# A four-layer graph network on one Trainium2 core: first-layer messages stored as sorted rows, the second pass of the first layer loading them in order, and the third layer summing with a scan and writing with plain scatters

## The chip, the cores and the metric

The kernel runs on 1 core of one Trainium2 chip. The metric is device time in microseconds (us) of one execution, as the median of several runs. The engines are named as in the profile: PE (TensorE matmul), PEld (its weight load), DVE (VectorE), ACT (ScalarE), POOL (GpSimd), SP (SyncE). A queue of DMA instructions stands under the engine that issues it (SPq, ACTq, POOLq).

## The reference

The input is node features `x` of 64 columns (50 chunks of 2048 rows in the kernel), about 50,000 edges `src`, `dst`, and 32 features of each edge. Four layers follow one another, each on `h = relu(layernorm(x))`, with `x = x + layer(h)`:

```python
# layer 1 (PNA), twice: recv=dst, send=src ("s2d") and recv=src, send=dst ("d2s")
m   = concat(xt[recv], xt[send]) @ preW + preb
agg = concat(mean(m), min(m), max(m), std(m))      # over the edges of one recv node
out = concat(xt, agg, agg * amp, agg / amp) @ postW + postb
# layer 2 (GCN): segment_sum(norm * x[source], target) @ W
# layer 3
messages = concat(nf[n1], nf[n2], edge_features) @ fe_w.T + fe_b   # n1 = src, n2 = dst
factors  = softmax(leaky_relu(messages, 0.01), axis=1)             # 16 columns
sums     = segment_sum(factors, n1)
z        = concat(nf, sums) @ fh_w.T + fh_b
# layer 4: two GAT layers (segment softmax over dst)
```

## The kernel before

Edges are taken in `B` = 98 batches of `BS` = 512, as `TB` = 4 groups of 128 edges, one edge to a partition. The edge list is in dst order. Stages follow one another behind a barrier; within a stage each engine has a program of its own, in the order written, and semaphores tie them. There is no scheduler. The stages around the change, in order:

- `given_order`, `prepare_order` (order "a") and `norm_count_pass`: the order by dst with its flags (is this edge's node that of the edge before), counts and the columns `index_a`; layer norm of all nodes.
- `s2d_sort_pass`: for each batch, POOL gathers the two end rows of each edge (8 indirect DMAs, L1407), PE multiplies, DVE runs two scans along the 512 edges (running sum and running maximum, cut where the node changes), and POOL scatters the aggregates (4, L1414). Beside that it makes the messages of the other direction (`back`, stored to `msgs` in dst order by SP, L1459) and works out each edge's place in the order by src; POOL scatters rows of four integers there (`rows_b`, 4 per batch, L1422), four batches late.
- `prepare_order` (order "b"): reads `rows_b` three times (shifted by one row), makes flags, counts and `index_b`.
- `pna_pass` for d2s: POOL gathers each batch's messages from `msgs` through `index_b` (4 indirect DMAs, L697), PE transposes them (L757), ACT makes message, square, both signs and the penalty (L784 to L796), DVE scans (L824, L826), mean and variance pass between DVE and ACT (L830, L802, L834, L835, L804), PE makes three products (L765, L766), DVE combines them in 12 small operations (L846, L848, L850), POOL scatters (4, L705). Message, pair, penalty and product tiles are single.
- `pna_out_pass`, `sum_pass` (GCN, 4 gathers L1315 and 4 scatters L1322 for each batch), `gcn_out_pass` (50 chunks; writes `base2` and 32 columns `ends` of each node).
- `message_pass` (layer 3): 8 gathers of `ends` rows per batch in dst order (L1884), softmax on DVE and ACT, then a 128x512 comparison of keys for each of the four groups (L2006, L2011), a PE product with it (L1933) that sums the factors of equal src in the batch, and 4 scatters that add in memory (`compute_op=ALU.add`, L1873). Each batch's scatters wait for those of the batch before.
- `sums_out_pass`, `gat1_pass`, `gat2_pass` (layer 4).

Of the kernel before, what the change touches and what calls it, by code (L numbers as in the profile page):

```python
# [19 lines left out]
P = 128  # L20
D = 64
TB = 4
BS = TB * P
CJ = 16
# [9 lines left out]
DAW = D + 1  # L34
ZW = 2 * CJ * DAW // TB
# [614 lines left out]
def pna_pass(nc, S, K, side, table, index, gather_fields, end_field, flags, counts, aggregates, other=None):  # L650
# [3 lines left out]
    n = side.name  # L654
    per = len(gather_fields)
    with Stage(nc) as c:
        def sb(x, shape, dt=F32):
            return c.enter_context(nc.sbuf_tensor(f"{n}_{x}", shape, dt))

# [3 lines left out]
        def sem(x):  # L663
            return c.counter(f"{n}_{x}")

        ends = sb("ends", [P, TB, per, D])
        fl, pen = [sb(f"fl{u}", [P, 2, BS]) for u in range(2)], sb("pen", [P, BS])
        ht = sb("ht", [P, BS])
        msg, pair = sb("msg", [P, BS]), sb("pair", [P, BS])
        sums = sb("sums", [P, BS])  # L670
        tops, agg = ([sb(f"{x}{u}", [P, BS]) for u in range(2)] for x in ("tops", "agg"))
        square = sb("square", [P, BS])
        last_sum, last_top, sign = sb("last_sum", [P, 1]), sb("last_top", [P, 1]), sb("sign", [P, 1])
        back = sb("back", [P, TB, D])
        part = sb("part", [P, D])
        rows = sb("rows", [P, TB, DAW])
        p_t, p_m, p_b = ps("p_t", [P, BS]), ps("p_m", [P, BS]), ps("p_b", [P, TB, D])
        p_o = ps("p_o", [P, 2, 2, 256])

        gathered = [sem(f"gathered{k}") for k in range(TB)]  # L680
        flags_in = [sem(f"flags_in{u}") for u in range(2)]
        turned, scattered, ht_made, m_ready, x_made, b_ready, b_taken, \
            b_stored, pen_made, mean_made, square_made, var_made, std_made, out_ready, rows_made, own, init = (
                sem(x) for x in (
                    "turned", "scattered", "ht_made", "m_ready", "x_made",
                    "b_ready", "b_taken", "b_stored", "pen_made", "mean_made", "square_made",
                    "var_made", "std_made", "out_ready", "rows_made", "own", "init"))

        with nc.Block() as block:
            @block.gpsimd  # L690
            def _(pool):
                def gather(g):
                    for k in range(TB):
                        after(pool, turned, (g - 1) * TB + k + 1)
                        pool.nop(nofuse=True)
                        for j, f in enumerate(gather_fields):
                            pool.indirect_dma_start(  # L697
                                ends[:, k, j, :], None, table, slots_of(index, f, g, k)
                            ).then_inc(gathered[k], 16)

                def scatter(h):
                    for k in range(TB):
                        pool.wait_ge(rows_made, h * TB + k + 1)
                        pool.nop(nofuse=True)
                        pool.indirect_dma_start(aggregates, slots_of(index, end_field, h, k),  # L705
                                                rows[:, k, :], None, bounds_check=S.NP - 1, oob_is_err=False
                                                ).then_inc(scattered, 16)

                for g in range(S.B):
                    gather(g)  # L710
                    if g >= 2:
                        scatter(g - 2)
                scatter(S.B - 2)
                scatter(S.B - 1)
                for k in range(TB):
                    pool.wait_ge(gathered[k], 16 * per * S.B)
                pool.wait_ge(scattered, 16 * TB * S.B)

            @block.sync
            def _(sp):  # L720
                def body(g, u, m):
                    if not (isinstance(g, int) and g < 2):
                        sp.wait_ge(mean_made, g - 1)
                    sp.dma_start(fl[u][:, :, :], flags[0:2, bass.ds(g * BS, BS)].partition_broadcast(P)
                                 ).then_inc(flags_in[u], 16)
                    if other:
                        ready(sp, b_taken, g)
                        sp.dma_start(other[1][bass.ds(g * BS, BS), :].rearrange("(k p) f -> p k f", p=P),
                                     back[:, :, :]).then_inc(b_stored, 16)

                skewed(sp, S.B // 2, body, nothing)
                if other:
                    sp.wait_ge(b_stored, 16 * S.B)

            @block.tensor
            def _(pe):
                def messages(g, u, m):
                    if other:
                        before(pe, ht_made, g)
                        for k in range(TB):  # L740
                            ready(pe, gathered[k], g, 16 * per)
                            pe.transpose(p_t[:, k * P:(k + 1) * P], ends[:, k, :, :].rearrange("p a f -> p (a f)"),
                                         K.ident[:, :]).then_inc(turned, 1)
                        ready(pe, ht_made, g)
                        before(pe, x_made, g)
                        pe.matmul(p_m[:, :], side.pre[:, :], ht[:, :], start=True, stop=True).then_inc(m_ready, 1)
                        before(pe, b_taken, g)
                        for k in range(TB):
                            ins = pe.matmul(p_b[:, k, :], ht[:, k * P:(k + 1) * P], other[0].pre[:, 0:D],
                                            start=True, stop=True)  # L750
                        ins.then_inc(b_ready, 1)
                    else:
                        before(pe, x_made, g)
                        for k in range(TB):
                            ready(pe, gathered[k], g, 16 * per)
                            pe.nop(nofuse=True)
                            pe.transpose(p_m[0:D, k * P:(k + 1) * P], ends[:, k, 0, :], K.ident[:, :]  # L757
                                         ).then_inc(turned, 1)

                def products(g, u, m):  # L760
                    ready(pe, std_made, g)
                    before(pe, rows_made, g, TB)
                    for k in range(TB):
                        o = p_o[:, k // 2, k % 2, 0:NS]
                        pe.matmul(o, agg[u][:, k * P:(k + 1) * P], side.mean_std[:, :], start=True, stop=False)  # L765
                        pe.matmul(o, tops[u][:, k * P:(k + 1) * P], side.max_min[:, :], start=False, stop=True  # L766
                                  ).then_inc(out_ready, 1)
# [2783 lines left out]
```

## Time and profile before

| | us |
|---|---|
| median of 3 runs | 11714.21 (11702.63 to 11715.26) |
| the profiled execution's own time | 11707.38 |
| its span | 11705.6 |
| DVE busy / POOL busy / PE busy | 7451.7 / 6877.4 / 7377.2 |

Busy time is the sum of an engine's instructions. The stages have different limits, so these shares say little alone; the views by stage below carry the argument. An indirect DMA on POOL is busy while its descriptors are made, and its data moves later on the 16 DMA engines. "issue" as the cause of idle time means that the engine waited for nothing that the profile shows.

### The profile page before, as it was taken

How to read it: one execution, taken by the hardware profiler on the slowest of the kernel's cores; microseconds unless marked ns; L12 is line 12 of the kernel's file. 1: busy time of each engine (PE TensorE's matmuls, PEld its weight loads, DVE VectorE, ACT ScalarE, POOL GpSimd, SP SyncE). 2: the span in 40 equal slices, each digit the busy share in tenths (PEclk: the TensorE clock that was granted, in tenths of full speed). 3: DMA queues.
4: the chain of work that ended last, by engine and by line, in shares of the span. 5: the costliest groups of instructions: out<-in, count | busy, mean ns of one | idle time of the engine just before them, and what ended most of it. 6: DMA issues, size and time to landing. Idle time of an engine off the chain costs nothing. (4 is left out here: it accounts for less than half of the span.)

```text
span 11705.6 us, 129137 instructions
## 1 busy us (share of the span) xinstructions
PE 7377.2 (63%) x34406; PEld 5501.1 (47%) x34406; DVE 7451.7 (64%) x18794; ACT 3198.8 (27%) x5974; POOL 6877.4 (59%) x6374
## 2 busy tenths in 40 slices
PE   3556666664555575333465555557888888887776
PEld 2445555553444454222353222225666666665665
DVE  6978888886666685222694333335676777776665
ACT  0122222222333342000121000004776333332111
POOL 0067777775777403777206777772111777776777
PEclk8677777776666797555566666666777999996555
DMA  5333432222222384111342222222333223222222
GB/s 196 112 117 120 124 112 73 75 71 61 63 63 63 121 303 168 31 33 34 120 173 60 33 33 34 33 33 88 133 133 130 65 68 71 69 71 66 73 75 67
DMA packets 740797, 1043.53 MB, mean 89 GB/s; under 512 B 296013, under 2 KB 435324, under 8 KB 732885
## 3 DMA queue, kind: packets, MB, share of 16 engines
q1 hardware_dynamic: 431188, 598.10, 16.6%
q0 software_dynamic: 251408, 208.17, 8.9%
q10 hardware_dynamic: 57600, 230.22, 4.9%
q8 instruction: 259, 4.24, 0.2%
q14 instruction: 342, 2.79, 0.1%
HBM read 625.43 MB, written 436.10 MB: 91 GB/s over the span
## 5 line engine op out<-in xcount | busy, mean ns | idle before, releaser
L1512 PE MATMUL s2d_p_row<-s2d_at,s2d_hot_turned 128*128 128x208 f16 x3136 | 553.6, 366 | 772.0 <-DVE s2d_found L1676 771.4
L1407 POOL DMA_INDIRECT s2d_ends<-h,index_a x784 | 805.9, 1028 | 238.8 <-issue 238.8
L1884 POOL DMA_INDIRECT m_got<-ends,index_a x784 | 751.2, 958 | 238.8 <-issue 218.4
L1512 PEld LDWEIGHTS s2d_p_row<-s2d_at,s2d_hot_turned 128*128 128x128 f16 x3136 | 420.5, 140 | 879.6 <-issue 446.2
L1315 POOL DMA_INDIRECT gcn_got<-scaled,index_a x392 | 376.9, 961 | 678.1 <-POOLq L64 558.9
L1873 POOL DMA_INDIRECT base<-m_rows,m_target x392 | 656.9, 1676 | 124.2 <-issue 118.9
L1994 DVE TENSOR_TENSOR m_m<-m_p_m,m_got 128x64 f32<-128x64 f32 x98 | 22.0, 225 | 1035.1 <-DMA m_got<-ends,index_a 1035.1
L2301 POOL TENSOR_TENSOR v_hx<-v_x,weights_bias 128x1024 f32<-128x1024 f32 x50 | 119.7, 2395 | 931.1 <-DMA out_nodes<-v_ob 921.7
L1941 PE MATMUL m_p_o<-weights_sum_w,m_tot 16*128 16x64 f32 x784 | 187.1, 415 | 649.0 <-ACT m_tot L1968 649.0
L1933 PE MATMUL m_p_tot<-m_same,m_factors 128*16 128x512 f32 x784 | 563.3, 886 | 11.2 <-DVE m_factors L2026 10.3
L697 POOL DMA_INDIRECT d2s_ends<-msgs,index_b x392 | 456.8, 1165 | 164.5 <-issue 117.3
L1322 POOL DMA_INDIRECT gcn_delta<-gcn_rows,index_a x392 | 471.2, 1202 | 124.8 <-issue 119.6
L705 POOL DMA_INDIRECT agg_b<-d2s_rows,index_b x392 | 394.0, 1005 | 230.5 <-DVE d2s_rows L850 163.3
L1941 PEld LDWEIGHTS m_p_o<-weights_sum_w,m_tot 16*128 16x128 f32 x784 | 171.7, 318 | 742.0 <-issue 742.0
L1422 POOL DMA_INDIRECT rows_b<-keys_rows,s2d_rank x392 | 430.0, 1097 | 137.2 <-issue 111.3
L2561 POOL DMA_INDIRECT tx<-a_rows,index_a x392 | 422.3, 1077 | 142.2 <-issue 118.3
L1750 PE MATMUL gcn_p_t<-ident,gcn_got 128*64 128x128 f32 x392 | 153.7, 393 | 534.2 <-DMA gcn_got<-scaled,index_a 398.7
L2573 POOL DMA_INDIRECT a_pair<-hx,a_src_half x392 | 388.2, 990 | 150.8 <-issue 118.2
L3080 POOL DMA_INDIRECT b_got<-tx,index_a x392 | 389.5, 994 | 142.7 <-issue 118.9
L1414 POOL DMA_INDIRECT agg_a<-s2d_rows,index_a x392 | 401.7, 1025 | 119.5 <-issue 96.0
L1777 DVE TENSOR_TENSOR_SCAN gcn_sums<-gcn_fl,gcn_last,gcn_vals 64x512 f32<-64x512 f32 x98 | 125.1, 1277 | 543.7 <-ACT gcn_vals L1765 273.4
L3071 POOL DMA_INDIRECT out_nodes<-b_rows,index_a x392 | 400.6, 1022 | 119.5 <-issue 119.2
(515 smaller groups left out, 23593.2 us busy)
## 6 DMA issues: line engine op xcount, KB each, us to landing
hx<-v_hx ACTq DMA_DIRECT2D x50, 1152.0 KB
s2d_fl<-flags_a SPq DMA_DIRECT2D x98, 512.0 KB
d2s_fl<-flags_b SPq DMA_DIRECT2D x98, 512.0 KB
tx<-v_tx ACTq DMA_DIRECT2D x50, 528.0 KB, 2.7
agg_a<-zeros POOLq DMA_DIRECT2D x25, 1040.0 KB, 41.2
agg_b<-fill_b SPq DMA_DIRECT2D x25, 1040.0 KB
o_ga<-agg_a SPq DMA_DIRECT2D x50, 520.0 KB, 7.3
o_gb<-agg_b SPq DMA_DIRECT2D x50, 520.0 KB, 8.4
```

Source lines behind the costliest of these rows:

```text
L697: pool.indirect_dma_start(ends[:, k, j, :], None, table, slots_of(index, f, g, k)).then_inc(gathered[k], 16)
L705: pool.indirect_dma_start(aggregates, slots_of(index, end_field, h, k), rows[:, k, :], None, bounds_check=S.NP - 1, oob_is_err=False).then ...
L1322: pool.indirect_dma_start(self.target[0], slots_of(self.index, self.target[1], h, k), self.rows[:, k, :], None, bounds_check=S.NP - 1, oob ...
L1407: pool.indirect_dma_start(ends[g % NG][:, k, j, :], None, table, slots_of(index, j, g, k)).then_inc(gathered[g % NG][k], 16)
L1414: pool.indirect_dma_start(aggregates, slots_of(index, 2, h, k), rows[h % NR][:, k, :], None, bounds_check=S.NP - 1, oob_is_err=False).then ...
L1422: pool.indirect_dma_start(rows_out[:, :], bass.IndirectOffsetOnAxis(rank[h % NR][:, k:k + 1], 0), keys.rows[:, h, k, :], None).then_inc(pl ...
L1512: ins = pe.matmul(p_row[:, i, 0:S.HI], hot_turned[u][:, j, k * P:(k + 1) * P], at[u][:, w, j, :], start=(w == 0 and j == 0), stop=(w == 1 ...
L1873: pool.indirect_dma_start(node_rows, bass.IndirectOffsetOnAxis(target[h % NG][:, k:k + 1], 0), rows[h % 2][:, k, :], None, compute_op=ALU. ...
L1884: pool.indirect_dma_start(got[g % NG][:, k, j, :], None, ends, slots_of(index, 1 - j, g, k)).then_inc(gathered[g % NG], 16)
L1933: ins = pe.matmul(p_tot[0:MSG, :], factors[u][:, k, :], same[u][:, k, :], start=(k == 0), stop=(k == TB - 1))
L2561: pool.indirect_dma_start(tx, slots_of(index, 2, h, k), rows[h % NR][:, k, 0:NW2], None, bounds_check=S.NP - 1, oob_is_err=False).then_inc ...
L3071: pool.indirect_dma_start(out, slots_of(index, 2, h, k), rows[h % NR][:, k, :], None, bounds_check=S.NP - 1, oob_is_err=False).then_inc(sc ...
```

## The change

Five parts:

1. `s2d_sort_pass` scatters a row of 98 numbers (392 bytes: 64 of message, src, dst, 32 of edge features) for each edge into `msgs` at its place by src, where it scattered 16 bytes to `rows_b`. The linear store of `msgs` goes; a load of the edge features comes, in a ring of six `back` tiles; ACT makes two more copies of 128x4. A place now waits for `b_taken` and `attr_in` too.
2. `sorted_order` replaces `prepare_order` "b": it reads the keys out of the sorted rows, which it loads whole (four pieces of 98 partitions x 50,176 bytes, 19.7 MB), where 2.4 MB were loaded.
3. `d2s_pass` replaces `pna_pass`: SP loads messages in order (no gathers), tiles are in rings of 2 to 4, loops are written out, ACT scales two of the products (8 operations of 128x64), DVE combines with 3 operations of 128x256 in place of 12 of 128x64.
4. `gcn_out_pass` stores rows of 96 columns (32 of `ends`, 64 of `base2`), for which ACT copies 128x1024 once in a chunk.
5. `message_pass` goes in src order: indices from the sorted rows (`who`), 8 gathers of 384 bytes, one scan of 16x512 in place of the comparisons, and 4 plain scatters of (sum + node row), with index `index_b` that leaves out all but a node's last edge.

```diff
@@ s2d_sort_pass
 def place(h):
     pool.wait_ge(rank_made, h + 1)
+    pool.wait_ge(b_taken, h + 1)
+    pool.wait_ge(attr_in[h % NB], 16 * (h // NB + 1))
     pool.nop(nofuse=True)
     for k in range(TB):
-        pool.indirect_dma_start(rows_out[:, :], bass.IndirectOffsetOnAxis(rank[h % NR][:, k:k + 1], 0),
-                                keys.rows[:, h, k, :], None).then_inc(placed[h % NR], 16)
+        pool.indirect_dma_start(msgs, bass.IndirectOffsetOnAxis(rank[h % NR][:, k:k + 1], 0),
+                                back[h % NB][:, k, :], None).then_inc(placed[h % NR], 16)
@@ sorted_order (new), SP
+    for k in range(TB):
+        if k >= 2:
+            sp.wait_ge(keys_taken, k - 1)
+        sp.dma_start(piece[k % 2][:, :, :], by_batch[:, k * P:(k + 1) * P, :]).then_inc(loaded[k % 2], 16)
@@ d2s_pass (new), SP and ACT
+    sp.dma_start(got[r][:, :, :], table[where, 0:D].rearrange("(k p) f -> p k f", p=P)
+                 ).then_inc(loaded[r], 16)
...
+    def scaled(g):
+        u = g % 2
+        act.wait_ge(out_ready, g + 1)
+        if g >= 2:
+            act.wait_ge(rows_made, g - 1)
+        for j, by in enumerate((counts.amp, counts.ramp)):
+            for k in range(TB):
+                ins = act.activation(part[u][:, j, k, :], outs(u, j + 1)[:, k, :], ACT.Copy,
+                                     scale=by[:, g, k:k + 1])
+        ins.then_inc(part_made, 1)
...
+    for s in range(B + 2):
+        if 1 <= s <= B:
+            roots(s - 1)
+        if s >= 2:
+            scaled(s - 2)
+        if s + 2 < B:
+            take(s + 2)
+        if s < B:
+            squares(s)
+        if s + 2 < B:
+            take_pairs(s + 2)
@@ d2s_pass, DVE
+    for s in range(B + 2):
+        if s < B:
+            scans(s)
+        if s >= 2:
+            put(s - 2)
+        if s < B:
+            variance(s)
@@ gcn_out_pass, ACT
+    act.copy(row[u][:, :, 2 * MSG:ER], z[u][:, :, :]).then_inc(row_made, 1)
@@ message_pass, POOL
-    if h:
-        pool.wait_ge(scattered, 16 * TB * h)
-    pool.indirect_dma_start(node_rows, bass.IndirectOffsetOnAxis(target[h % NG][:, k:k + 1], 0),
-                            rows[h % 2][:, k, :], None, compute_op=ALU.add).then_inc(scattered, 16)
+    pool.indirect_dma_start(node_rows, bass.IndirectOffsetOnAxis(index[:, h, k:k + 1], 0),
+                            rows[h % NR][:, k, :], None, bounds_check=S.NP - 1, oob_is_err=False
+                            ).then_inc(scattered[h % NR], 16)
@@ message_pass, DVE
-    masks(s)
+    link(dve.tensor_tensor_scan(tot[u][:, :], fl[v][:, :], p_tot[u][0:MSG, :], last[:, 0:1],
+                                ALU.mult, ALU.add))
```

On ACT in the d2s stage, one batch of before (names ending in a digit are copies of a tile in a ring):

```order
L784 ACTIVATE d2s_msg<-d2s_p_m,d2s_bias 64x512
L790 ACTIVATE d2s_msg<-d2s_p_m,d2s_bias 64x512
L791 ACTIVATE d2s_pair<-d2s_p_m,d2s_bias 64x512
L792 ACTIVATE d2s_pair<-d2s_p_m,d2s_nbias 64x512
L796 ACTIVATE d2s_pen<-d2s_fl1 128x512
L802 ACTIVATE d2s_square<-d2s_agg1 64x512
L804 ACTIVATE d2s_agg1<-d2s_agg1 64x512
```

and one step of the changed kernel at the same place:

```order
L878 ACTIVATE d2s_agg1<-d2s_agg1 64x512
L887 ACTIVATE d2s_part0<-d2s_p_o0,counts_b1 128x64 x4
L887 ACTIVATE d2s_part0<-d2s_p_o0,counts_b2 128x64 x4
L860 ACTIVATE d2s_msg2<-d2s_p_m0,d2s_bias 64x512
L861 ACTIVATE d2s_msg2<-d2s_p_m0,d2s_bias 64x512
L873 ACTIVATE d2s_square<-d2s_agg0 64x512
L865 ACTIVATE d2s_pair2<-d2s_p_m0,d2s_bias 64x512
L866 ACTIVATE d2s_pair2<-d2s_p_m0,d2s_nbias 64x512
L869 ACTIVATE d2s_pen2<-d2s_fl2 128x512
```

The seven operations of one batch are now spread over four batches: root of s-1, scaling of s-2, messages of s+2, square of s.

On DVE in the layer-3 stage of the changed kernel, one step:

```order
L2079 TENSOR_TENSOR m_m<-m_p_m,m_got 128x64
L2080 TENSOR_TENSOR m_m<-m_m,m_got 128x64
L2081 SCALAR_TENSOR_TENSOR m_m<-m_m 128x64
L2083 TENSOR_REDUCE m_top<-m_m 128x4
L2084 TENSOR_TENSOR m_m<-m_m,m_top 128x64
L2114 TENSOR_TENSOR m_rows<-m_p_o,m_got 128x256
L2104 SCALAR_TENSOR_TENSOR m_tot<-m_fl,m_last,m_p_tot 16x512
L2106 COPY m_last<-m_tot 16x1
L2090 TENSOR_REDUCE m_total<-m_ex 128x4
L2091 RECIPROCAL m_total<-m_total 128x4
L2094 TENSOR_TENSOR m_factors<-m_ex,m_total 128x64
L2071 CAST m_who<-m_edge 128x8
```

The eight operations of 128x512 (L2006, L2011) are gone from it, and one scan (L2104) stands there, which reads one of its two inputs from PSUM (`m_p_tot`).

## Rows read from the trace of the kernel before

**Rows 1.** The page's first line: the span.

```profile
span 11705.6 us, 129137 instructions
```

**Rows 2.** Stretch: length, busy PE, PEld, DVE, ACT, POOL; clock; DMA share; GB/s.

```profile
2770.00:2782.00 12.00, 0.00 (x0) 0.00 (x0) 0.11 (x1) 1.28 (x1) 0.00 (x0) 0.50 0.62 201
4011.00:4545.00 534.00, 406.25 (x2576) 310.61 (x2576) 453.09 (x544) 220.56 (x393) 0.00 (x0) 0.97 0.83 293
...
626.00:2765.00 2139.00, 1331.57 (x7648) 1109.44 (x7646) 1733.87 (x5097) 540.68 (x882) 1638.08 (x1569) 0.76 0.33 96
2803.00:4006.00 1203.00, 619.28 (x1960) 505.32 (x1960) 758.29 (x1964) 453.01 (x687) 850.81 (x784) 0.64 0.20 62
...
5685.00:6205.00 520.00, 326.27 (x1175) 290.58 (x1175) 474.83 (x632) 117.37 (x195) 0.00 (x0) 0.66 0.46 167
6215.00:7990.00 1775.00, 1019.43 (x2744) 478.62 (x2744) 670.43 (x2259) 164.78 (x393) 1407.87 (x1176) 0.64 0.24 33
```

**Rows 3.** Groups on POOL, 700 to 2700 us: busy, mean ns, idle before.

```profile
L1407 POOL DMA_INDIRECT s2d_ends<-h,index_a x737 | 759.2, 1030 | 224.6 <-issue 224.6
L1422 POOL DMA_INDIRECT rows_b<-keys_rows,s2d_rank x373 | 409.5, 1098 | 113.7 <-issue 106.1 <-PE s2d_p_t L1476 7.6
```

**Rows 4.** Waits, longest first, in the d2s stage (2804 to 4006 us).

```profile
PE d2s_p_m L757 <- DMA d2s_ends<-msgs,index_b: 430.8, 290, 11.4
...
ACT d2s_msg L784 <- PE d2s_p_m L757: 252.9, 96, 11.5
DVE d2s_sums L824 <- ACT d2s_pen L796: 238.6, 96, 10.7
```

**Rows 5.** Groups in the d2s stage.

```profile
L705 POOL DMA_INDIRECT agg_b<-d2s_rows,index_b x392 | 394.0, 1005 | 230.5 <-DVE d2s_rows L850 163.3 <-issue 67.2
...
L848 DVE SCALAR_TENSOR_TENSOR d2s_part<-d2s_p_o,counts_b,d2s_part 128x64 f32<-128x64 f32 x392 | 111.1, 284 | 52.5 <-DVE d2s_part L846 10.7
L846 DVE SCALAR_TENSOR_TENSOR d2s_part<-d2s_p_o,counts_b,d2s_minus 128x64 f32<-128x64 f32 x392 | 110.5, 282 | 46.2 <-DVE d2s_rows L850 20.7
L850 DVE TENSOR_TENSOR d2s_rows<-d2s_p_o,d2s_part 128x64 f32<-128x64 f32 x392 | 88.1, 225 | 13.6
```

**Rows 6.** Small ACT operations elsewhere in the trace.

```profile
L3179 ACT COPY b_carry<-b_p_a 128x65 f32<-128x65 f32 x294 | 60.3, 205 | 301.8 <-PE b_p_a L3151 301.8
...
L2778 ACT ACTIVATE a_mv<-a_off 128x64 f32<-128x64 f32 x98 | 31.0, 317 | 154.2 <-DVE a_off L2844 154.2
```

**Rows 7.** Groups on POOL in the layer-3 stage.

```profile
L1884 POOL DMA_INDIRECT m_got<-ends,index_a x784 | 751.2, 958 | 238.8 <-issue 218.4 <-DMA base<-m_rows,m_target 20.4
L1873 POOL DMA_INDIRECT base<-m_rows,m_target x392 | 656.9, 1676 | 124.2 <-issue 118.9 <-ACT m_rows L1974 2.9 <-DVE m_target L2017 2.4
```

**Rows 8.** The GCN stage's scatters, and two instructions in order of time there.

```profile
L1322 POOL DMA_INDIRECT gcn_delta<-gcn_rows,index_a x392 | 471.2, 1202 | 124.8 <-issue 119.6 <-DVE gcn_rows L1787 5.2
...
5000.77 1.28 DVE L1777 TENSOR_TENSOR_SCAN gcn_sums<-gcn_fl,gcn_last,gcn_vals 64x512 f32<-64x512 f32 x1 [5.51 <-issue]
5001.26 1.58 POOL L1322 DMA_INDIRECT gcn_delta<-gcn_rows,index_a  x1 [0.30 <-issue]
```

**Rows 9.** In order of time, s2d stage: DVE reads one input from PSUM.

```profile
1604.25 0.37 DVE L1676 CUSTOM_DVE_ANT_0 s2d_junk<-s2d_hot_hi,s2d_p_row 128x208 f32<-128x208 f16 x1
1604.42 0.94 POOL L1407 DMA_INDIRECT s2d_ends<-h,index_a  x1 [0.31 <-issue]
```

**Rows 10.** In order of time: first load of order b, first use after all three.

```profile
2770.26 0.34 SPq L423 DMA_DIRECT2D order_b_cur<-rows_b  x1
...
2781.89 0.61 DVE L437 CAST order_b_key<-order_b_cur 98x512 f32<-98x512 int32 x1 [34.15 <-DMA order_b_nxt<-rows_b]
```

**Rows 11.** Groups in `gcn_out_pass`.

```profile
L1103 ACT COPY e_t_t<-e_t_p 128x512 f32<-128x512 f32 x98 | 56.0, 586 | 140.0 <-PE e_t_p L1095 135.4 <-DVE e_ends L2134 4.6
L925 ACT ACTIVATE e_norm_sq<-e_norm_off 128x1024 f32<-128x1024 f32 x48 | 50.8, 1057 | 184.5 <-DVE e_norm_off L903 184.5
L2134 DVE TENSOR_TENSOR e_ends<-e_p_z,weights_msg_b 128x256 f32<-128x256 f32 x98 | 40.6, 414 | 0.0
```

More of the change, by code:

```diff
@@ L656, in pna_pass, with d2s_pass @@
+def d2s_pass(nc, S, K, side, table, index, flags, counts, aggregates):
+    n = "d2s"
+    B, NG, NM, NR = S.B, 4, 3, 4
     with Stage(nc) as c:
@@ L658, in sb, with many, two @@
             return c.enter_context(nc.sbuf_tensor(f"{n}_{x}", shape, dt))
+        def many(x, shape, count):
+            return [sb(f"{x}{u}", shape) for u in range(count)]
+        def two(x, shape):
+            return many(x, shape, 2)
         def ps(x, shape):
@@ L674, in pna_pass @@
[L674 to L687, printed above, removed]
+        got = [sb(f"got{r}", [P, TB, D]) for r in range(NG)]
@@ new lines, in d2s_pass @@
+        fl, pen = many("fl", [P, 2, BS], NM), many("pen", [P, BS], NM)
+        msg, pair = many("msg", [P, BS], NM), many("pair", [P, BS], NM)
+        sums, tops, agg = sb("sums", [P, BS]), two("tops", [P, BS]), two("agg", [P, BS])
+        square = sb("square", [P, BS])
+        last_sum, last_top = sb("last_sum", [P, 1]), sb("last_top", [P, 1])
+        part = two("part", [P, 2, TB, D])
+        rows = [sb(f"rows{r}", [P, TB, DAW]) for r in range(NR)]
+        p_m = [ps(f"p_m{u}", [P, BS]) for u in range(2)]
@@ L691, in _ @@
             def _(pool):
-                def gather(g):
+                for h in range(B):
+                    pool.wait_ge(rows_made, h + 1)
+                    pool.nop(nofuse=True)
                     for k in range(TB):
[L694 to L699, printed above, removed]
@@ L719, in _ @@
+                for r in range(NR):
+                    pool.wait_ge(scattered[r], 16 * TB * len(range(r, B, NR)))
             @block.sync
             def _(sp):
[L721 to L729, printed above, removed]
@@ L735, in _ @@
             @block.tensor
             def _(pe):
[L737 to L758, printed above, removed]
@@ L1889, in _ @@
                     scatter(h)
-                pool.wait_ge(scattered, 16 * TB * B)
+                for r in range(NR):
+                    pool.wait_ge(scattered[r], 16 * TB * len(range(r, B, NR)))
             @block.sync
@@ L1984, in _ @@
+                    act.activation(ex[u][:, :, :], msg[u][:, :, :], ACT.Exp).then_inc(ex_made, 1)
+                for g in range(2):
+                    copy_edges(g)
+                for s in range(B):
+                    if s + 2 < B:
+                        copy_edges(s + 2)
+                    exps(s)
             @block.vector
```

623 lines of the change are left out of this document (340 added, 283 removed).

## The prediction

> **What bounds the kernel now.** I read the stages first, each over its own stretch. The profiled execution took 11707.4 us by its own time, 11705.6 by its span [rows 1]; the median of the three runs is 6.8 us higher. The busy time by stretch [rows 2] gives, for 98 batches each, 21.8 us a batch in the s2d stage (2139 us), 12.3 in the d2s stage (1203 us) and 18.1 in layer 3 (1775 us). The reader is to see that no engine is busy all the time in the d2s stretch: of 12.28 us a batch PE works 6.32, DVE 7.74, ACT 4.62, POOL 8.68. In layer 3 POOL works 1408 of 1775 us, in the s2d stage 1638 of 2139.
>
> Then the groups on POOL. In the s2d stage POOL does 16 indirect DMAs a batch; one is 1.044 us busy (1638.08 over 1569) and 0.305 us pass before each for nothing but issue (224.6 over 737), with no wait worth speaking of [rows 2, 3]. 16 x 1.349 = 21.6, against 21.8 measured: this stage is POOL's. In layer 3 the same sum is 8 x (0.958 + 0.305) + 4 x (1.676 + 0.316) = 18.07, against 18.11 [rows 7]: also POOL's alone. The waits of the d2s stage [rows 4] tell another story: PE waits for the gathers (430.8 us), ACT for PE's transposes (252.9), DVE for ACT's penalty (238.6). That is one chain through four engines with single buffers, and nobody's work fills it.
>
> **Part 1, rows scattered in the s2d stage.** The number of POOL's indirect DMAs stays 16. What differs is the width, 392 bytes for 16. The trace shows that POOL's time doesn't follow the width: 128-byte gathers take 0.958 us [rows 7], 256-byte ones 1.030, and the 16-byte scatter 1.098 [rows 3], which is the dearest of them. I take 0. The two new waits of POOL (`b_taken`, `attr_in`) are for a batch four turns, some 87 us, old. Were they late, gathers, places and scatters behind them in POOL's row would all be. ACT's two 128x4 copies, at most 0.2 us each (a 128x65 copy takes 0.205 [rows 6]), fall on an engine busy 541 of 2139 us [rows 2], and the linear store that goes pays for the load that comes. Bounds: a gain of 10 us if the queues are lighter; a loss if the wide scattered rows cost like the dearest indirect DMA in the trace, 1.676 us [rows 7]: 392 x (1.676 - 1.098) = 227 us.
>
> A rule speaks against this part. The Trainium skill, "DMA: Bandwidth & Descriptors", section Specifications, says that transfers under 512 bytes are done by reading, modifying and writing, and miss line rate. By it the rows of 392 bytes would be no worse than those of 16 or 256 bytes, which are under it too; by the rule as by the rows above this term is 0, but it makes the loss above thinkable, as the data is 24 times as much.
>
> **Part 2, order b.** From the first load to its first use 11.6 us pass [rows 10] for 2.41 MB. Now 50,176 rows of 392 bytes are loaded, 19.67 MB. That stretch moved 201 GB/s, start and end included; the long stream of `pna_out_pass` 293 GB/s [rows 2]. So between 67 and 98 us. A load of 75 us behaves more like the long stream, so I take 75. Its price is 75 - 11.6 = +63 us, with +55 to +100 as bounds. All engines wait for it, nothing covers it. The casts and scans after it are about the same.
>
> The Trainium skill, "DMA: Bandwidth & Descriptors", section "Why a DMA increments its semaphore by 16 and not by 1", says how many DMA engines one transfer is spread over: the largest number up to 16 that divides its slowest dimension, here 14 for 98 partitions. With 293 GB/s at a share of 0.83 as 16 engines' rate, 14 of them would give 309 GB/s and 64 us, 11 us less than I take; no row shows 14.
>
> **Part 3, the d2s stage.** Per step, from the stretch's busy times [rows 2] and the groups [rows 5, 6, 11]:
> - ACT keeps its 4.62 us and gets 8 operations of 128x64. The nearest rows are a 128x65 copy of PSUM at 0.205 us and a 128x64 activation at 0.317 [rows 6]. I take 0.27, between them, as the scale read for each partition makes it more than the plain copy. 4.62 + 8 x 0.27 = 6.8; with some 0.03 us between instructions 7.2. Bounds 6.5 and 7.5.
> - DVE loses (111.1 + 110.5 + 88.1) / 98 = 3.16 us [rows 5] and gets three operations of 128x256 at 0.414 [rows 11], 1.24: 7.74 - 3.16 + 1.24 = 5.8, about 6.2 with the gaps.
> - PE keeps 6.32, at a granted clock of 0.64, that is mostly the 1.2 GHz level.
> - POOL has four scatters, 4 x (1.005 + 0.305) = 5.2 [rows 5], and what DVE's scans hold up (below), at most 1.7 more.
>
> So ACT is the longest row, and the question is whether the chain lets it run. In a step ACT does root of s-1, scaling of s-2, messages of s+2, square of s, pairs of s+2. Setting DVE's three parts beside it: scans end at about 3.5 us, where ACT reaches the square at about 4.3; the square is done at 5.0 and the variance at 6.2, before ACT's next root at 7.2. PE's products start behind the root and end some 5 us later, before ACT wants them a step on. Messages come from SP four batches ahead. Each wait has a microsecond or more of room, so the period is ACT's: 98 x 7.2 + 20 for the first load and the two steps at the end = 726 us, against 1203: **-477**. Bounds: 6.6 (-535) to 9.0 (-300).
>
> **Part 4, `gcn_out_pass`.** ACT's copy costs as much as its 128x1024 square, 1.057 us; ACT waits 1.4 us before each of its two copies a chunk for PE, 2.8 in all, and DVE is busy 475 of 520 us [rows 2, 11]. The copy lies in ACT's wait. Without cover it would be 50 x 1.06 = 53 us. 26 MB more are written at a DMA share of 0.46. I take 0, bounds 0 and +20. The layer norm stage loses four column operations of DVE, each at most the 0.61 us of a cast of 98x512 [rows 10]: -2.
>
> **Part 5, layer 3.** POOL keeps 8 gathers and 4 scatters a batch. The adding scatter at 1.676 becomes a plain one. In the d2s stage that takes 1.005 and 0.305 between [rows 5]: 8 x 1.263 + 4 x 1.31 = 15.34. DVE's step falls to a dozen small operations and one scan, far below; PE loses the 128x512 products. So POOL keeps the bound.
>
> What could hold POOL up is DVE's scan. In the GCN stage an indirect DMA that starts during a scan ends 0.8 us after the scan's end: 1.58 us [rows 8] where 1.005 is usual, and so the mean of that group is 1.202. But that scan reads both inputs from SBUF. A DVE operation that reads one from PSUM doesn't do it: beside it POOL's DMA took 0.94 [rows 9]. The new scan reads `m_p_tot` in PSUM. The bound upward, with the GCN group's mean and gaps, is 8 x 1.263 + 4 x 1.52 = 16.2. I take 15.4: (18.11 - 15.4) x 98 = **-266**, bounds -187 and -285.
>
> The Trainium skill, "Advanced Engine Details and Errata", section Mode Summary, says that VectorE's second SBUF port is shared with GpSimd, and that the modes with two ports want source and destination in SBUF. By that rule too a scan out of PSUM leaves POOL alone; the trace agrees (0.94 against 1.58).
>
> **The sum.** 11707.4 + 63 - 477 - 266 - 2 = 11025, against the profiled execution; 6.8 more for the median: **11032 us**, 5.8% less.
>
> **Rivals.**
> - *As above* (0.60): 10950 to 11110.
> - *The scan holds POOL up* (0.15): a layer-3 batch takes 16.2; 79 us more, 11110. For it: the GCN group; against: the 0.94 beside a PSUM reader [rows 9].
> - *The chain still rules the d2s stage* (0.15). If square, variance and root don't interleave as laid out, or flags (512 KB a batch, ring of three) come late, a step takes 9 us: 98 x 1.8 = 176 more, 11210. For it: before, ACT and DVE waited for one another [rows 4]; against: the room computed above.
> - *The wide rows back up POOL's queue* (0.10), the one on the other side. In the s2d stage each place at 1.676 costs 227: 11260. It decides the sign when a place costs 682 / 392 = 1.74 us more than now, 2.84 us: then the time is 11714 or above. Nothing in the trace comes near it; of the 0.10 I give 0.03 to slower and 0.01 to no change.
>
> A difference of less than 0.2% can't be told from none here. Faster 0.96, same 0.01, slower 0.03. The range 10940 to 11230 takes in the first three cases nearly whole, and leaves out most of the fourth and the good luck beyond all bounds.
>
> **What would show each step.** In the profile after: the d2s stage at 726 us (660 to 900), with ACT over 90% busy and its waits small; layer 3 at 1510 us with its scatters at 1.0 us and POOL's idle time all issue; the load of order b at 75 us; the s2d stage at 2139 with its places at 1.1 us; `gcn_out_pass` at 520. The prediction is wrong if ACT waits for DVE in the d2s stage, if the places lengthen, or if POOL waits in layer 3 for rows or indices.

## The result: 10928 us, 6.6% less

The changed kernel takes 10927.8 us (median of 4 runs, 10910.5 to 10940.8), the kernel before 11708.4 us in runs beside it (11702.1 to 11715.3). The ratio is 0.9336, 95% interval 0.9322 to 0.935. The prediction had the direction, the mechanism and the two stages that give the gain, but its 11032 us are 104 us too many, and the time lies 12 us below the low end of its range, 10940. The profiled execution took 10932.7 us.

First the span and the busy times by stretch, in the order and with the columns of [rows 1, 2]: s2d, load of order b, d2s, `pna_out_pass`, `gcn_out_pass`, layer 3.

```profile
span 10931.1 us, 123161 instructions
```

```profile
624.00:2768.00 2144.00, 1330.06 (x7647) 1106.18 (x7645) 1735.05 (x5096) 559.22 (x1078) 1640.58 (x1568) 0.76 0.34 102
2773.00:2855.00 82.00, 0.00 (x0) 0.00 (x0) 0.94 (x5) 1.28 (x1) 0.00 (x0) 0.50 0.81 239
2876.00:3518.00 642.00, 394.75 (x1960) 359.83 (x1960) 574.40 (x1080) 600.07 (x1471) 422.09 (x392) 0.86 0.43 117
3520.00:4060.00 540.00, 406.30 (x2584) 310.16 (x2584) 458.58 (x550) 223.07 (x398) 0.00 (x0) 0.97 0.82 292
5178.00:5720.00 542.00, 333.13 (x1200) 296.32 (x1200) 490.07 (x650) 168.11 (x250) 0.00 (x0) 0.66 0.57 213
5727.00:7230.00 1503.00, 561.59 (x2351) 426.50 (x2348) 360.74 (x1175) 82.62 (x197) 1136.57 (x1176) 0.50 0.17 39
```

In the d2s stretch ACT is now busy 93% of the time and DVE 89%, in the place of 38% and 63% [rows 2]; POOL, which had 8.68 us of work a batch, has 4.31. In layer 3 the granted clock is 0.50, the 1.2 GHz level, in the place of 0.64, and PE, DVE and ACT do less; POOL alone decides there.

The stretches above leave out what lies between them. Counted from the first load or gather of each stage to that of the next, in us:

| stage | before | after | difference | forecast |
|---|---|---|---|---|
| s2d | 2143.7 | 2149.7 | +6.0 | 0 |
| order b | 32.7 | 103.4 | +70.7 | +63 |
| d2s | 1208.5 | 643.2 | -565.3 | -477 |
| `gcn_out_pass` | 549.2 | 554.9 | +5.7 | 0 |
| layer 3 | 1776.4 | 1505.4 | -271.0 | -266 |
| all others | 5995.1 | 5974.5 | -20.6 | -2 |
| span | 11705.6 | 10931.1 | -774.5 | -682 |

Stages are read from one profiled execution of each kernel. The last row but one is mostly layer 4's first stage (1600.7 to 1584.0 us), which the change doesn't touch; in the kernels below, which leave it alone too, it takes 1582 to 1596 us, so I read nothing into it.

The groups of the d2s stage, which answer to [rows 5] (busy us, mean ns | idle before, releaser), and its longest waits, which answer to [rows 4]:

```profile
L806 POOL DMA_INDIRECT agg_b<-d2s_rows,index_b x392 | 422.1, 1077 | 325.5 <-DVE d2s_rows L941 229.0 <-issue 96.6
L842 PE MATMUL d2s_p_o<-d2s_mean_std,d2s_agg 128*128 128x192 f32 x784 | 240.2, 394 | 221.9 <-ACT d2s_agg L878 221.9
L887 ACT ACTIVATE d2s_part<-d2s_p_o,counts_b 128x64 f32<-128x64 f32 x784 | 170.9, 329 | 5.9 <-PE d2s_p_o L843 3.5
L918 DVE TENSOR_TENSOR_SCAN d2s_sums<-d2s_fl,d2s_last_sum,d2s_msg 128x512 f32<-128x512 f32 x98 | 125.8, 1284 | 18.5 <-ACT d2s_pen L869 13.2 <-PE d2s_p_o L843 2.4
```

```profile
POOL agg_b L806 <- DVE d2s_rows L941: 229.0, 95, 141.6
PE d2s_p_o L842 <- ACT d2s_agg L878: 221.9, 89, 5.3
...
DVE d2s_sums L918 <- ACT d2s_pen L869: 13.2, 9, 6.9
```

The waits of PE for gathers, of ACT for PE and of DVE for ACT, 239 to 431 us each before, are gone. POOL waits for DVE and PE for ACT, and both may: each has time to spare. The two engines that wait for next to nothing, ACT and DVE, are the two that are full. One step of ACT, in order of time:

```profile
3203.65 0.63 ACT L878 ACTIVATE d2s_agg<-d2s_agg 64x512 f32<-64x512 f32 x1
3204.30 1.74 ACT L887 ACTIVATE d2s_part<-d2s_p_o,counts_b 128x64 f32<-128x64 f32 x8
3205.88 0.69 ACT L860 ACTIVATE d2s_msg<-d2s_p_m,d2s_bias 64x512 f32<-64x512 f32 x1
3206.59 0.68 ACT L861 ACTIVATE d2s_msg<-d2s_p_m,d2s_bias 64x512 f32<-64x512 f32 x1
3207.17 0.61 ACT L873 ACTIVATE d2s_square<-d2s_agg 64x512 f32<-64x512 f32 x1
3207.81 0.68 ACT L865 ACTIVATE d2s_pair<-d2s_p_m,d2s_bias 64x512 f32<-64x512 f32 x1
3208.51 0.68 ACT L866 ACTIVATE d2s_pair<-d2s_p_m,d2s_nbias 64x512 f32<-64x512 f32 x1
3209.21 0.63 ACT L869 ACTIVATE d2s_pen<-d2s_fl 128x512 f32<-128x512 f32 x1
3209.86 0.63 ACT L878 ACTIVATE d2s_agg<-d2s_agg 64x512 f32<-64x512 f32 x1
```

From root to root (the root is L878, the square root that makes the deviation) 6.21 us. Read the group of eight scalings against its neighbours: recorded at 329 ns each they would fill 8 x 0.329 = 2.63 us, yet the row gives 1.74 us for all eight, and the next operation starts 1.58 us after the first. Their records overlap; what one costs the engine is 1.58 / 8 = 0.20 us. The larger operations don't overlap so: each starts 0.02 us after the record before it ends, the square alone 0.10 before. DVE's step, from scan to scan, is nearly as long:

```profile
3203.46 1.28 DVE L918 TENSOR_TENSOR_SCAN d2s_sums<-d2s_fl,d2s_last_sum,d2s_msg 128x512 f32<-128x512 f32 x1
...
3209.57 1.28 DVE L918 TENSOR_TENSOR_SCAN d2s_sums<-d2s_fl,d2s_last_sum,d2s_msg 128x512 f32<-128x512 f32 x1
```

That is 6.11 us. Then the groups on POOL, which answer to [rows 3, 7] and to the first row of [rows 8]:

```profile
L1971 POOL DMA_INDIRECT m_got<-ends,m_who x784 | 745.4, 951 | 802.4 <-DVE m_who L2071 563.8
L1496 POOL DMA_INDIRECT s2d_ends<-h,index_a x784 | 815.9, 1041 | 239.1 <-issue 237.0
L1412 POOL DMA_INDIRECT gcn_delta<-gcn_rows,index_a x392 | 471.6, 1203 | 126.2 <-issue 119.8
L1513 POOL DMA_INDIRECT msgs<-s2d_back,s2d_rank x392 | 427.4, 1090 | 139.7 <-issue 119.3
L1959 POOL DMA_INDIRECT base<-m_rows,index_b x392 | 391.2, 998 | 119.4 <-issue 119.4
```

(Of the 802.4 us of idle time before `m_got`, 563.8 go by before layer 3 begins, while POOL has no work in `gcn_out_pass`.) The places of 392 bytes take 1090 ns, those of 16 bytes took 1098: the width cost POOL nothing here. Layer 3's plain scatters take 998 ns for 1676. Last the load of order b [rows 10], now in four pieces:

```profile
2773.44 43.69 SPq L685 DMA_DIRECT2D order_b_piece<-msgs  x4
...
2795.75 0.28 DVE L707 COPY order_b_key<-order_b_piece 98x128 f32<-98x128 f32 x1 [22.14 <-DMA order_b_piece<-msgs]
...
2857.88 0.28 DVE L707 COPY order_b_key<-order_b_piece 98x128 f32<-98x128 f32 x1 [17.14 <-DMA order_b_piece<-msgs]
```

From the first issue to the last piece 84.4 us, 233 GB/s for 19.67 MB.

### The profile page after: what moved, and what is told of

It is laid out like the page before. It is cut to its first block and busy times, and to the rows that moved or that the text cites. A ratio compares the mean times of both kernels' runs of the same rounds, so it can differ in the third digit from the quotient of the medians.

```text
span 10931.1 us, 123161 instructions
## 1 busy us (share of the span) xinstructions
PE 6678.0 (61%) x34010; PEld 5289.4 (48%) x34010; DVE 6955.7 (64%) x16828; ACT 3330.2 (30%) x6808; POOL 6157.2 (56%) x5978
## 5 line engine op out<-in xcount | busy, mean ns | idle before, releaser
L1971 POOL DMA_INDIRECT m_got<-ends,m_who x784 | 745.4, 951 | 802.4 <-DVE m_who L2071 563.8
L2008 PE MATMUL m_p_m<-weights_edge_w,m_at 32*128 32x16 f32 x784 | 181.8, 368 | 840.7 <-DVE m_m L2084 839.4
L806 POOL DMA_INDIRECT agg_b<-d2s_rows,index_b x392 | 422.1, 1077 | 325.5 <-DVE d2s_rows L941 229.0
L2008 PEld LDWEIGHTS m_p_m<-weights_edge_w,m_at 32*128 32x128 f32 x784 | 174.1, 323 | 885.1 <-issue 882.8
L1513 POOL DMA_INDIRECT msgs<-s2d_back,s2d_rank x392 | 427.4, 1090 | 139.7 <-issue 119.3
L2434 PEld LDWEIGHTS v_p_o<-weights_conv,v_g 128*128 128x128 f32 x3200 | 442.4, 225 | 64.5 <-issue 64.5
L1959 POOL DMA_INDIRECT base<-m_rows,index_b x392 | 391.2, 998 | 119.4 <-issue 119.4
L2667 POOL DMA_INDIRECT a_dst<-hx,index_a x392 | 386.4, 986 | 119.5 <-issue 118.8
```

What stands on the lines that cost most here:

```text
L806: pool.indirect_dma_start(aggregates, bass.IndirectOffsetOnAxis(index[:, h, k:k + 1], 0), rows[h % NR][:, k, :], None, bounds_check=S.NP - ...
L1513: pool.indirect_dma_start(msgs, bass.IndirectOffsetOnAxis(rank[h % NR][:, k:k + 1], 0), back[h % NB][:, k, :], None).then_inc(placed[h % N ...
L1959: pool.indirect_dma_start(node_rows, bass.IndirectOffsetOnAxis(index[:, h, k:k + 1], 0), rows[h % NR][:, k, :], None, bounds_check=S.NP - ...
L1971: pool.indirect_dma_start(got[r][:, k, j, :], None, ends, bass.IndirectOffsetOnAxis(who[r][:, k, j:j + 1], 0)).then_inc(gathered[r], 16)
L2434: ins = pe.matmul(p_o[q][:, i * NW2:(i + 1) * NW2], g[f][q][v][:, i * P:(i + 1) * P], W.conv2[:, f, :], start=(f == 0), stop=(f == HALVES ...
L2667: pool.indirect_dma_start(dst[g % NG][:, k, :], None, hx, slots_of(index, 0, g, k)).then_inc(gathered[g % NG][k], 16)
```

## Experiments

All kernels are the changed one with the edit shown. "Stage" is counted as in the table.

### What sets the d2s step

**Half of the scalings.**

```
-                    for j, by in enumerate((counts.amp, counts.ramp)):
+                    for j, by in enumerate((counts.amp,)):
```

> The d2s stage with 4 of ACT's 8 scalings (the other scaler's part of the output is left out, the first is added twice). The stage took 643 us, 6.2 a batch. Theory A: a 128x64 scaling costs ACT 0.2 us from start to start, and ACT (6.2) and DVE (6.1) are both full; then ACT falls to 5.4, DVE stays, and the stage gains only about 10 us: 633. Rival R: ACT alone is the bound and DVE has room: 0.8 us a batch, 565.

Measured: stage 636.2 us, near the 633 of theory A; the rival, 565, is excluded. ACT is relieved of 0.8 us a step and DVE's row sets the step instead; ACT now waits.

```profile
ACT d2s_square L873 <- DVE d2s_agg L924: 62.1, 96, 1.9
```

**Twice the scalings**, eight more into a tile that nobody reads.

```
+                    for to in (spare, part):
                         for j, by in enumerate((counts.amp, counts.ramp)):
```

> The same output, but ACT does 16 scalings of 128x64 a batch, eight of them into a spare tile. This measures the price of one. Theory A: 0.2 us each, ACT 7.8 us a batch, stage 643 + 155 = 798 us. By the price in the prediction (0.27 busy and 0.03 between) it would be 643 + 235 = 878 us. If DVE were the bound and ACT had room, less than 798.

Measured: stage 795.3 us, 152.1 more, or 152.1 / 784 = 0.194 us for each scaling, which agrees with the step above and not with the 0.329 of its record:

```profile
3205.99 1.74 ACT L888 ACTIVATE d2s_spare<-d2s_p_o,counts_b 128x64 f32<-128x64 f32 x8
3207.57 1.80 ACT L888 ACTIVATE d2s_part<-d2s_p_o,counts_b 128x64 f32<-128x64 f32 x8
3209.14 0.73 ACT L860 ACTIVATE d2s_msg<-d2s_p_m,d2s_bias 64x512 f32<-64x512 f32 x1
```

**No constant on DVE.**

```
-                    dve.tensor_tensor(rows[r][:, :, 0:D], rows[r][:, :, 0:D],
-                                      side.minus0[:, :].unsqueeze(1).to_broadcast([P, TB, D]), ALU.add)
```

> DVE leaves out the addition of the constant (one 128x256 operation of three, 0.45 us a batch; this part of the output is missing). Theory A: ACT keeps 6.2, so the stage stays at 635 to 643 us. Rival D: DVE alone is the bound: 44 us less, 600.

Measured: stage 642.0 us. DVE alone made lighter gives nothing, as ACT alone gave 7 us.

**Both edits at once.**

> Four scalings and the constant's addition left out together (both parts of the output missing). Theory A: DVE at 5.65 is now the longer row, ACT 5.4: 50 us less, 593. Rival R (ACT alone): 565. Rival D (DVE alone): 600, as without the constant.

Measured: stage 594.0 us, 49 less. Two engines are full together: each hides what the other is relieved of.

**The gathers back on POOL.** The rows are gathered in order from a written list, in the changed kernel's buffers.

```
-                    sp.dma_start(got[r][:, :, :], table[where, 0:D].rearrange("(k p) f -> p k f", p=P))
+                        for k in range(TB):
+                            pool.indirect_dma_start(got[g % NG][:, k, :], None, table,
+                                                    bass.IndirectOffsetOnAxis(order[:, g, k:k + 1], 0))
```

> Only the ordered load is undone in the d2s stage: POOL gathers the same rows with four indirect DMAs a batch (indices in order), ring of four, scatters four batches late; all else as changed. If POOL's count is the point: 8 x (about 1.0 + 0.305) and two scans that hold it up, 0.6 to 0.9 us each, make 11.6 to 12.2 us a batch, stage 1150 to 1210 us, where before was 1209: then the buffers and the reordering alone bring nearly nothing. If the buffers are the point, POOL stays near 10.5 and the stage at 1030 us.

Measured: stage 1192.6 us, kernel 11497.8. With eight indirect DMAs a batch on POOL, deeper buffers and moved scalings bring 16 us of the 565; the ordered load by SP then brings the other 549. The split holds in this order only: no run has the ordered load with the single buffers of before. Nor does POOL's own row fill the stage: its two groups are busy 830.6 us and 209.2 go to issue, 10.6 us a batch, and 141 more go to waits for DVE's rows. The stage is as long as expected, but two scans that hold POOL up are not the whole of it. The waits are those of [rows 4] again:

```profile
PE d2s_p_m L842 <- DMA d2s_got<-msgs,d2s_order: 564.4, 87, 8.1
ACT d2s_msg L870 <- PE d2s_p_m L842: 490.4, 88, 7.3
```

### Layer 3

**The scatter adds again** (`compute_op=ALU.add` on the changed kernel's scatters).

> Layer 3 as changed, but with scatters that add in memory (the node row is then added twice, so this part of the output differs). Stage 1505 us now. If the adding is what was saved, 4 x (1.676 - 0.998) = 2.7 us a batch, 266 us: 1771. If it was the wait for the previous batch's scatters or the DVE and PE work, it stays near 1505.

Measured: layer 3 takes 1739.3 us, 234 of the 271 given back.

```profile
L1959 POOL DMA_INDIRECT base<-m_rows,index_b x369 | 584.2, 1583 | 112.5 <-issue 112.5
```

That is 32 us short of the expected 1771: the adding scatter takes 1.583 us here (369 of the 392 are recorded) and took 1.676 before, and 392 x 0.093 = 36 us, the size of the 37 that stay. Why it is shorter here no run shows.

**The scan's input from SBUF.** ACT copies the turned factors out of PSUM and the scan reads the copy.

```
+                    act.copy(ft[u][:, :], p_tot[u][0:MSG, :]).then_inc(ft_made, 1)
-  ... fl[v][:, :], p_tot[u][0:MSG, :], last[:, 0:1], ...
+  ... fl[v][:, :], ft[u][:, :], last[:, 0:1], ...
```

> Layer 3 as changed, but ACT copies the turned factors to SBUF and the scan reads both inputs there. Theory of the prediction: a scan that reads SBUF alone holds up one indirect DMA of POOL a batch, by 0.6 to 0.9 us when it is hit: stage 1505 + 60 to 90. Rival: scans of 16 partitions don't hold POOL up: 1505.

Measured: 1512.3 us, 7 more. The expectation of 60 to 90 missed. **The scan run twice**, first with its input in PSUM (a second result that nobody reads), then with it in SBUF:

> Layer 3 as changed, with the scan done twice in a row (2.6 us on DVE, longer than POOL's 1.29 us from one indirect DMA to the next), both reading the turned factors from PSUM. If a scan that reads PSUM doesn't hold up POOL, the stage stays at 1505 us. Rival: any scan holds it up, then one DMA a batch ends 0.6 us or more late: 1565 and up.

> The same with both scans reading SBUF alone. One scan fell between two of POOL's DMAs and cost nothing (1512 us); two in a row can't. If scans out of SBUF hold up POOL as in the GCN stage, at least one DMA a batch is 0.8 us or more late: stage 1512 + 70 to 130. Rival: 16 partitions are too few to hold it up: 1512.

Measured: 1507.6 us from PSUM, as expected without a hold-up; 1514.2 us from SBUF, where 70 to 130 more were expected: a miss again. The scatters of the two, PSUM first, then SBUF:

```profile
L1960 POOL DMA_INDIRECT base<-m_rows,index_b x392 | 391.2, 998 | 121.8 <-issue 118.8 <-DVE m_rows L2119 2.9
```

```profile
L1961 POOL DMA_INDIRECT base<-m_rows,index_b x392 | 396.2, 1011 | 121.1 <-issue 119.4 <-DVE m_rows L2130 1.7
```

One scatter a batch starts while a scan runs. Beside scans from PSUM that one takes 0.98 us (0.98 to 1.00 in all 93), beside scans from SBUF 1.03 us on average (92 of them, most at 0.98 to 1.09, two at 1.50 and 1.54). So there is something with SBUF, 0.05 us a batch, and nothing with PSUM. It isn't what happens in the GCN stage of before, where the one scatter a batch that starts during the scan takes 1.80 us on average and the others 1.00. That scan has 64 partitions and this one 16; whether that is the reason no run here shows.

### The load of order b

**The keys alone.** Of each row of 392 bytes only the 4-byte key is loaded.

```
-                    sp.dma_start(piece[k % 2][:, :, :], by_batch[:, k * P:(k + 1) * P, :])
+                    sp.dma_start(key[:, k * P:(k + 1) * P].unsqueeze(2), by_batch[:, k * P:(k + 1) * P, D:D + 1])
```

> Order b loads only the 50,176 keys, 4 bytes each, straight from the rows, in place of 19.7 MB. No row of the trace shows such a load. If the bytes set the time, it takes some 15 us and the stage 103 us falls to 35. If the number of pieces sets it, at 9 ns a piece and engine over 14 engines, 32 us and up, stage 50 to 60; if a short read costs as much as a row of 392 bytes, no gain: 103.

Measured: the stage takes 50.4 us for 103.4, as in the second case. The same kernel timed beside the one before:

> The kernel with the keys alone loaded, as in the look before, now timed beside the kernel before. That look gave 10878.35 us, 49 to 54 us under the changed kernel, and its stage of order b was 50.4 us against 103.4. If that stage is all that moved, the median is 10870 to 10890 us and the ratio to the kernel before 0.928 to 0.931; if the look was a lucky one, the median is the changed kernel's 10928 us, 0.9336.

Measured: 10862.4 us (5 runs, 10857.4 to 10871.4), ratio 0.9288, interval 0.9275 to 0.9301; the ratio is as expected, the median 8 us below the expected band; the kernel before was 12.6 us quicker on this chip as well (11695.8 us). Its load:

```profile
2765.24 22.74 SPq L682 DMA_DIRECT2D order_b_key<-msgs  x4
...
2797.22 0.69 DVE L705 TENSOR_TENSOR order_b_same<-order_b_key 98x511 f32<-98x511 f32 x1 [31.80 <-DMA order_b_key<-msgs]
```

50,176 pieces of 4 bytes arrive in 32.0 us where the whole rows took 84.4: 1% of the bytes, 38% of the time.

**The load over 112 partitions.** The same 19.67 MB in four pieces of 112 x 43,904 bytes, in the place of 98 partitions (the keys are loaded behind them, which is not counted).

> The same 19.7 MB are loaded, as four pieces of 112 partitions x 43,904 bytes instead of 98 x 50,176, and then the keys alone (32 us) are loaded behind them and used. If a load over 98 partitions is spread over 14 DMA engines only, and one over 112 over all 16, the pieces take 84 x 14/16 = 74 us instead of 84, first issue to the keys' issue. If memory sets the rate, 84 still.

Measured: 80.7 us from the first piece's issue (2770.41) to the keys' (2851.09). 74 was expected if the number of DMA engines that a transfer is spread over (14 or 16) sets the rate, 84 if not. The run lies between, nearer to the second. A stretch inside each load, 98 partitions first, tells more (the last two numbers are the busy share of the 16 DMA engines and GB/s):

```profile
2798.00:2815.00 17.00, 0.00 (x0) 0.00 (x0) 0.00 (x0) 0.00 (x0) 0.00 (x0) 0.50 0.88 248
```

```profile
2790.00:2810.00 20.00, 0.00 (x0) 0.00 (x0) 0.00 (x0) 0.00 (x0) 0.00 (x0) 0.50 1.04 261
```

In three such stretches with 98 partitions the share is 0.83 to 0.88 and the rate 248 GB/s; in three with 112 it is 0.99 to 1.04 at 250 to 261. 14 busy engines of 16 would be 0.875. So the shares fit 14 engines and 16, but the rate rises far less than their number; what sets it no run shows.

### A version that beats both, and what stood in its way

**Lighter on both full engines.** The keys alone; SP loads each row twice side by side, so that ACT makes both halves of the pair tile in one 128x512 operation; PE adds the constant with a matmul of one row, in the place of DVE.

```
+                        pe.matmul(o[:, 0:D], K.ones[0:1, 0:P], side.minus0[0:1, :], start=False, stop=False)
-                    act.activation(pair[v][0:D, :], p_m[u][0:D, :], ACT.Identity, bias=side.bias[0:D, 0:1])
-                    act.activation(pair[v][D:P, :], p_m[u][0:D, :], ACT.Identity, bias=side.nbias[:, 0:1], scale=-1.0)
+                    act.activation(pair[v][:, :], p_m[u][:, :], ACT.Identity, bias=side.sbias[:, 0:1],
+                                   scale=sign[:, 0:1])
```

> A version that may beat both: order b loads the keys alone, and in the d2s stage both engines' rows are shortened at once: SP loads each row twice, so that one ACT operation of 128x512 (0.78 us) makes both signs instead of two (1.36), and PE adds the constant, so that DVE drops one 128x256 operation. ACT 5.6, DVE 5.65 a batch: stage 590 us instead of 643, order b 50 instead of 103, together 106 us less than the changed kernel, about 10825. Rival: PE, which gets four more products a batch, becomes the bound if its clock is granted at the 1.2 GHz level (7.5 us a batch): stage 750.

Measured: 11210.9 us, ratio 0.9577, interval 0.9564 to 0.959. The d2s stage takes 974.0 us for an expected 590; the rival with PE as the bound had 750. The two edits apart:

> The lighter kernel without its constant matmul: the keys alone, SyncE loads each row twice, TensorE turns 128 columns, and ScalarE makes both halves of the pair tile in one operation; VectorE adds the constant as in the changed kernel. If the constant matmul is what made the lighter kernel slow, the second sums take 630 to 645 us (VectorE's 6.11 us a batch) with TensorE mostly at 2.4 GHz. If the doubled load and the wide transposes pulled the clock down to 1.2 GHz, TensorE needs 4 x (0.80 + 0.80) + 0.86 = 7.2 us a batch and the stage takes about 710 us. The kernel takes 10875 or 10945 us.

> The keys alone, and the constant added on TensorE by a matmul of one row and 64 columns a place, with the loads, the transposes and ScalarE's pair operations as in the changed kernel. In the lighter kernel TensorE was busy throughout at 1.2 GHz: 4 x (0.78 + 0.61 + 0.80) + 0.86 = 9.6 us a batch. If the constant matmul did that alone, the stage takes 930 to 970 us here too and the kernel about 11190 us. If it takes both edits to fill TensorE, the clock stays at 2.4 GHz, a batch needs TensorE for about 5 us, ScalarE's 6.1 us rule, and the stage takes 600 to 640 us.

Measured: sign only 635.3 us, as expected; the constant's matmul only 974.7, 5 above its band of 930 to 970. All of it is the matmul. A stretch of 300 us inside the stage, of the sign only and then of the matmul only:

```profile
3000.00:3300.00 300.00, 204.41 (x980) 191.43 (x980) 285.12 (x539) 269.35 (x685) 236.74 (x196) 0.84 0.58 146
```

```profile
3000.00:3300.00 300.00, 300.00 (x874) 222.84 (x873) 168.62 (x312) 193.83 (x468) 130.19 (x125) 0.50 0.27 81
```

PE busy 300 of 300 us at a granted clock of 0.50, the 1.2 GHz level: PE has become the bound, with 9.6 us a batch. The next pair changes one thing: the matmul has the identity as weights and the constant in all 128 rows, with the same sum as result.

```
-                        pe.matmul(o[:, 0:D], K.ones[0:1, 0:P], side.minus0[0:1, :], start=False, stop=False)
+                        pe.matmul(o[:, 0:D], K.ident[:, :], side.minus0[:, :], start=False, stop=False)
```

> As the constant on TensorE, but its matmul has the identity as weights and the constant in all 128 rows, so that the same 64 columns are fed with 128 rows and not with one. With one row the granted clock stood at 0.50 from the stage's first step to its last, at a TensorE that was busy all the time, and a step took 9.6 us. If the single-row matmuls keep the clock down, it rises here to 0.8 or more, TensorE needs 5.0 to 5.5 us a batch, ScalarE's 6.1 us rule, and the stage takes 600 to 640 us, the kernel about 10860 us. If it is the third matmul as such that fills TensorE before the clock can rise, the stage stays at 960 to 990 us and the kernel at 11195 us.

> The lighter kernel with the constant's matmul in 128 rows: keys alone, rows loaded twice, one operation for both halves of the pair tile, no constant on VectorE. If the single-row matmuls kept the clock down, ScalarE and VectorE rule again with 5.6 to 5.8 us each a batch: the stage takes 590 us (580 to 620) and the kernel 10815 us (10800 to 10850), ratio 0.925. If the third matmul as such did it, 974 and 11211 us, 0.958, as in the lighter kernel.

Measured, for the constant alone on PE: stage 645.7 us, 6 above the expected band, for 974.7 with one row.

```profile
3000.00:3300.00 300.00, 230.66 (x1352) 215.38 (x1351) 260.50 (x482) 294.00 (x723) 209.95 (x194) 0.90 0.46 123
```

ACT is full again (294 us), and the clock stands at 0.90. For the whole version: 10819.5 us (5 runs, 10815.6 to 10831.2), ratio 0.9244, interval 0.9231 to 0.9256; its stage takes 591.1 us, with the whole kernel a further 108 us below the changed one, 53 from order b and 52 from d2s. Its d2s stretch:

```profile
2825.00:3405.00 580.00, 422.52 (x2740) 392.40 (x2740) 531.04 (x980) 542.45 (x1373) 426.55 (x392) 0.97 0.60 151
```

## Why the prediction was wrong by 104 us, step by step

- **The d2s stage, -477 for -565: the step that failed.** That ACT's row sets the step and that the chain lets it run is right: ACT is full, DVE nearly so, and taking work from ACT or adding it moves the stage by what is taken or added, until DVE's 6.11 us come next. The term that was mis-sized is ACT's: "8 x 0.27 = 6.8; with some 0.03 us between instructions 7.2". Two parts of it were too large. A scaling costs 0.194 us, not 0.27, so eight take 1.55 to 1.58 us, not 2.16. And the gaps, 0.4 us in the sum, come to some 0.03 us in all: six of 0.02 us between the larger operations, less the 0.10 by which the square starts early, and none at the scalings. 4.60 + 1.58 + 0.03 = 6.21 is the step that the trace shows. Of the one microsecond too much, 98 steps make 98 us; the stage's ends, where I took 20 us, take about 35; so 83 us on the stretch, 88 on the stage, which is 5 us longer than the stretch before the change. My lower bound of 6.5 was too high because of the gaps: with the copy of 0.205 us and none of them it would have been 4.62 + 8 x 0.205 = 6.26.
- The trace of before could have told me. In `pna_out_pass` two copies of one kind stand as one row:

```profile
4030.73 1.05 ACT L1103 COPY o_t_t<-o_t_p 128x512 f32<-128x512 f32 x2
```

  Such a copy is recorded at 0.586 us [rows 11]; two take 1.05, so the second starts 0.46 us behind the first. The end of a record need not be when the engine takes the next instruction.
- **DVE 5.8 to 6.2 us**: 6.11. **POOL 5.2 to 6.9 us**: 4 x (1.077 + 0.305) = 5.5. Right.
- **PE "keeps 6.32"**: it took 4.03, as the granted clock rose from 0.64 to 0.86. It cost nothing, as PE isn't the bound here; the one-row matmul shows how it is when the clock doesn't rise.
- **Order b, +63 for +71.** The load took 84.4 us, inside the bounds of 67 and 98, not the 75 chosen nearer to the long stream: this step was too small by 8 us on the stage. The rule by which I set 64 us beside it, from the Trainium skill, "DMA: Bandwidth & Descriptors", section "Why a DMA increments its semaphore by 16 and not by 1", was farther off still. The busy share in the load, 0.83 to 0.88, fits its 14 engines; but the long stream moved 293 GB/s at a share of 0.83 [rows 2] and this load 248, so what failed in that estimate is the rate of one engine, not the number.
- **Layer 3, -266 for -271.** A batch takes 15.36 us where 15.4 was forecast; scatters at 998 ns, gathers at 951, POOL's gaps within the stage all issue. The rival in which the scan holds POOL up didn't come: of the changed kernel's scatters the 90 that start during a scan take 0.98 us. By the runs above it would have been small, 7 to 9 us on the stage, with SBUF inputs too. The row that the prediction leaned on [rows 9] was thin: a gather beside operations of 0.37 us, where the scan takes 1.26.
- **s2d, 0 for +6; `gcn_out_pass`, 0 for +6; the norm's -2** can't be told from the noise of the stages. The places did not lengthen: the rival with wide rows at 1.676 us is excluded by 1090 ns. In the kernels of the experiments, which have the changed s2d stage unaltered, it takes 2141 to 2147 us, and 2143.7 before: the 6 us are not the change's. `gcn_out_pass` takes 555 to 558 in all of them, 549 before, within the prediction's bound of +20.
- **The rival of 11210, the chain still rules**: excluded. ACT sits idle 6 us before its scalings in the whole stage.
- **The range.** It reached 92 us below the forecast, and the time is 104 below. In the trace 92 of them stand: 88 from the d2s stage, 5 from layer 3 and 19 from stages that the change doesn't touch, less 8 of order b and 12 of s2d and `gcn_out_pass`. The other 12 come from the step to the median: I added 6.8 us to the profiled execution, and the changed kernel's median is 4.8 below its own. With ACT's term right the forecast would have been 10944, 16 us above the time.

## What to carry to other kernels

Price small operations of one engine in a row by the start-to-start time of such a row in the trace, not by the recorded duration plus a gap; for ACT's 128x64 scalings the record was 1.7 times the cost. When POOL's row of indirect DMAs is the bound, order the data where it is written, so that a plain queue can read it: the count of the indirect DMAs decided here, not their width from 16 to 392 bytes. And when two engines are equally full, take from both or from neither; before a third one gets the work, look at what its clock does with it.

## What the hardware showed that I had not expected

- Eight 128x64 activations recorded at 329 ns each cost 194 ns each (step of 16 against step of 8).
- A matmul of one row and 64 columns, once for each of the 392 places, added 331 us to the stage and left the granted clock at 0.50 from its start to its end; with 128 rows it added 2 us and the clock stood at 0.90. All that differs is the number of rows and the weights. Its recorded mean went from 444 to 268 ns:

```profile
L838 PE MATMUL d2s_p_o<-d2s_minus,ones 1*128 1x64 f32 x250 | 85.7, 444 | 0.0
```

```profile
L838 PE MATMUL d2s_p_o<-d2s_minus,ident 128*128 128x64 f32 x386 | 70.5, 268 | 0.0
```

- A 4-byte element out of each of 50,176 rows loads in 32 us.
- A scatter that starts during a scan of 16 partitions out of SBUF takes 0.05 us more than beside one out of PSUM; one that starts during the GCN stage's scan of 64 partitions takes 0.8 us more than the others there.
